# Two-layer transformer stack: where the ternary sums, the ternary conversion and the copies of v are done

### Which function is being tuned?

```python
# layer 0
xn = layernorm(x)
x = x + taylor_linear_attention(xn) + top1_moe(xn)        # 8 experts, 1024 -> 4096 -> 1024
# layer 1
xn = layernorm(x)
q, k, v = xn @ W_Q + b_Q, xn @ W_K + b_K, xn @ W_V + b_V  # 32 heads of 32; v has 64 per head
q, k = rotary(q), rotary(k)                               # 16 virtual keys are appended
z = softmax(mask(q @ k.T / sqrt(32))) @ v
def ternary(w):
    scale = max(mean(abs(w)), 1e-8)
    return clip(round(w / scale), -1, 1)
h = gelu(xn @ ternary(W1) + b1)                           # 1024 -> 4096
x = x + z @ W_O + h @ ternary(W2) + b2
```

### Which lines change?

The sums of absolute values are taken by ScalarE at the end of layer 0: 44 tiles ahead of its first square root of the second norm, 20 between its copies of `xnT`, through four buffers (`wsum`) loaded from its own queue. The thresholds are made before the first barrier. The first two `Wb` pieces are loaded from the queue of the gathers, behind gathers 5 and 9. Sine and cosine come as bfloat16 in one transfer on the other queue. In stage d the v items are copied out by ScalarE, and VectorE converts 36 tiles beside them through three buffers. The other 28 are converted in chunk 0's attention through six buffers, loaded and stored by SyncE ahead of the first feed-forward pieces and `xch`. The copy of `W_O` into bfloat16 moves from the v stage to the start of chunk 1.

```diff
+    wsum = at("wsum", (128, 4, 1024), F32, qk_off)
+    wabs = at("wabs", (128, 2, 1024), BF16, xs_off)
+    redc = at("redc", (128, 2, 32), F32, temps_end + 704)
...
     rt2 = put("rt2", (128, 512), BF16)
+    bv_r = put("bv_r", (1, 2048), BF16)
+    toutd = put("toutd", (128, 2, 1024), BF16)
     Wb = put("Wb", (128, 2, 8, 512), BF16)
-    bv_r = put("bv_r", (1, 2048), BF16)
-    bv_r_end = cur[0]
-
-    wring = at("wring", (128, 8, 1024), F32, baseA)
-    wabs = at("wabs", (128, 2, 1024), BF16, baseA + 32 * KB)
-
+    assert baseV + 20 * KB >= temps_end + 960
+
+    wbufd = at("wbufd", (128, 3, 1024), F32, baseV)
+    wbuf = at("wbuf", (128, 6, 1024), F32, base0 + 64 * KB + 512)
...
+            if t in (5, 9):
+                w = (t - 5) // 4
+                e.dma_start(out=Wb[:, w, :, :], in_=wqk1[w]).then_inc(s_wb[w], 16)
...
+        e.wait_ge(s_tot, 1)
+        e.matmul(bank[6][:, 0:2], lhsT=CFc("ones32"), rhs=tot[:], start=True, stop=True
+                 ).then_inc(s_totp, 1)
...
+        def sum_load(i):
+            n = i // 2
+            e.dma_start(out=wsum[:, i % 4, :], in_=(w1_1, w2_1)[i % 2][:, n * 1024:n * 1024 + 1024]
+                        ).then_inc(s_ws[i % 4], 16)
+
+        def sum_tile(i):
+            e.wait_ge(s_ws[i % 4], 16 * (i // 4 + 1))
+            if i >= 2:
+                e.wait_ge(s_abs, i - 1)
+            e.activation(wabs[:, i % 2, :], wsum[:, i % 4, :], ACT.Abs,
+                         accum_out=redc[:, i % 2, i // 2:i // 2 + 1]).then_inc(s_abs, 1)
+            if 1 <= i and i + 3 < 64:
+                e.wait_ge(s_abs, i)
+                sum_load(i + 3)
+
+        e.wait_ge(s_wp[63 % 4], 16 * (63 // 4 + 1))
+        for i in range(4):
+            sum_load(i)
+        for i in range(44):
+            sum_tile(i)
         norm(0)
         for i in range(NT):
+            for k in range(44 + 20 * i // 16, 44 + 20 * (i + 1) // 16):
+                sum_tile(k)
+            if i == NT - 1:
+                e.drain().then_inc(s_sums, 1)
...
+        e.wait_ge(s_sums, 1)
+        e.tensor_reduce(tot[:], redc[:], AX, OP.add).then_inc(s_tot, 1)
+        e.wait_ge(s_totp, 1)
+        e.tensor_scalar(out=thr[:], in0=bank[6][:, 0:2], scalar1=1.0 / (1024 * 4096),
+                        scalar2=1e-8, op0=OP.mult, op1=OP.max)
+        e.drain()
+        e.tensor_scalar(out=nthr[:], in0=thr[:], scalar1=-0.5, scalar2=None, op0=OP.mult)
+        e.drain()
+        e.tensor_scalar(out=thr[:], in0=thr[:], scalar1=0.5, scalar2=None, op0=OP.mult)
...
     def d_pool(e):
-        e.dma_start(out=b2r[:], in_=b2_1).then_inc(s_b2r, 16)
-        e.dma_start(out=sincos[:, 0, :], in_=sin_in).then_inc(s_sc, 16)
-        e.dma_start(out=sincos[:, 1, :], in_=cos_in).then_inc(s_sc, 16)
         e.dma_start(out=bv_r[:], in_=bv1).then_inc(s_bv, 16)
         e.dma_start(out=krot[:, :, T:T + VKV], in_=vk1, allow_slow_non_contiguous=True
                     ).then_inc(s_vk, 16)
-        for w in range(8):
+        e.wait_ge(s_vz, 1)
+        e.dma_start(out=v_ext[0:VKV, NT, :, 0:64], in_=vv1).then_inc(s_vv, 16)
+        for w in range(2, 8):
             if 2 <= w < 6:
                 e.wait_ge(s_qkp, 16 * (w - 1))
             if w >= 6:
                 e.wait_ge(s_vp, 16 * (w - 5))
             e.dma_start(out=Wb[:, w % 2, :, :], in_=wqk1[w]).then_inc(s_wb[w % 2], 16)
-        e.wait_ge(s_vz, 1)
-        e.dma_start(out=v_ext[0:VKV, NT, :, 0:64], in_=vv1).then_inc(s_vv, 16)
-        e.dma_start(out=wo_sc, in_=wof1).then_inc(s_wos, 16)
-
+
+    ND = 36
 
     def d_sync(e):
-        for i in range(64):
-            if i >= 8:
-                e.wait_ge(s_abs, i - 7)
-            n = i // 2
-            e.dma_start(out=wring[:, i % 8, :], in_=(w1_1, w2_1)[i % 2][:, n * 1024:n * 1024 + 1024]
-                        ).then_inc(s_ws[i % 8], 16)
+        def load(i):
+            n = i % 32
+            e.dma_start(out=wbufd[:, i % 3, :], in_=(w1_1, w2_1)[i // 32][:, n * 1024:n * 1024 + 1024]
+                        ).then_inc(s_tl[0][i % 3], 16)
+
+        e.dma_start(out=sincos[:].rearrange("p a t -> p (a t)"), in_=sc_in).then_inc(s_sc, 16)
         e.dma_start(out=xnsp, in_=xnT[:]).then_inc(s_xsp, 16)
         e.wait_ge(s_rot, 64)
-        tern_load(e, 0)
-        tern_load(e, 1)
-        e.dma_start(out=qsp, in_=qrot[:, 1:4, :, :]).then_inc(s_qs, 16)
-        for i in range(32):
-            tern_store(e, i)
-            if i < 30:
-                tern_load(e, i + 2)
+        for i in range(3):
+            load(i)
+        for i in range(ND):
+            n = i % 32
+            e.wait_ge(s_td, i + 1)
+            if i + 3 < ND:
+                load(i + 3)
+            e.dma_start(out=(w1t_sc, w2t_sc)[i // 32][:, n * 1024:n * 1024 + 1024], in_=toutd[:, i % 2, :]
+                        ).then_inc(s_ts[0][i % 2], 16)
+            if i == 8:
+                e.dma_start(out=qsp, in_=qrot[:, 1:4, :, :]).then_inc(s_qs, 16)
         e.wait_ge(s_xsp, 16)
         e.wait_ge(s_qs, 16)
-
-
-    def tern_load(e, i):
-        n = i % 32
-        if i >= 2:
-            e.wait_ge(s_td[i % 2], i // 2)
-        e.dma_start(out=wbuf[:, i % 2, :], in_=(w1_1, w2_1)[i // 32][:, n * 1024:n * 1024 + 1024]
-                    ).then_inc(s_tl[i // 32][i % 2], 16)
-
-    def tern_store(e, i):
-        n = i % 32
-        e.wait_ge(s_td[i % 2], i // 2 + 1)
-        e.dma_start(out=(w1t_sc, w2t_sc)[i // 32][:, n * 1024:n * 1024 + 1024], in_=tout[:, i % 2, :]
-                    ).then_inc(s_ts[i // 32][i % 2], 16)
-
-    def tern(e, i):
-        m = i // 32
-        e.wait_ge(s_tl[m][i % 2], 16 * (i % 32 // 2 + 1))
-        if i % 32 >= 2:
-            e.wait_ge(s_ts[m][i % 2], 16 * (i % 32 // 2))
-        elif i >= 32:
-            e.wait_ge(s_ts[0][i % 2], 16 * 16)
-        e.tensor_scalar(out=tout[:, i % 2, :], in0=wbuf[:, i % 2, :], scalar1=nthr[:, m:m + 1],
-                        scalar2=None, op0=OP.is_lt)
-        e.drain()
-        e.scalar_tensor_tensor(out=tout[:, i % 2, :], in0=wbuf[:, i % 2, :], scalar=thr[:, m:m + 1],
-                               in1=tout[:, i % 2, :], op0=OP.is_gt, op1=OP.subtract
-                               ).then_inc(s_td[i % 2], 1)
+        for k in range(2):
+            e.wait_ge(s_ts[0][k], 16 * (ND // 2))
+
+    def ternary(e, m, dst, src):
+        e.tensor_scalar(out=dst, in0=src, scalar1=nthr[:, m:m + 1], scalar2=None, op0=OP.is_lt)
+        e.drain()
+        e.scalar_tensor_tensor(out=dst, in0=src, scalar=thr[:, m:m + 1], in1=dst, op0=OP.is_gt,
+                               op1=OP.subtract).then_inc(s_td, 1)
...
             ins.then_inc(s_qkb, 1)
-            e.wait_ge(s_ws[p % 8], 16 * (p // 8 + 1))
-            if p >= 2:
-                e.wait_ge(s_abs, p - 1)
-            e.activation(wabs[:, p % 2, :], wring[:, p % 8, :], ACT.Abs,
-                         accum_out=redc[:, p % 2, p // 2:p // 2 + 1]).then_inc(s_abs, 1)
-        e.drain().then_inc(s_sums, 1)
+        for n in range(64):
+            w, i = 4 + n // 16, n % 16
+            e.wait_ge(s_vp, n + 1)
+            if n == 0:
+                e.wait_ge(s_vz, 1)
+            e.copy(v_ext[:, i, (w - 4) * 8:(w - 4) * 8 + 8, 0:64],
+                   bank[4 + n % 4].rearrange("p (h r) -> p h r", h=8)).then_inc(s_ve, 1)
 
     def d_vector(e):
-        e.wait_ge(s_sc, 32)
+        e.memset(v_ext[:, NT, :, :], 0.0)
+        e.memset(v_ext[:, 0:NT, :, 64:65], 1.0)
+        e.drain()
+        e.memset(v_ext[:, NT, :, 64:65], 1.0).then_inc(s_vz, 1)
+        e.wait_ge(s_sc, 16)
...
-        e.wait_ge(s_sums, 1)
-        e.tensor_reduce(tot[:], redc[:], AX, OP.add).then_inc(s_tot, 1)
-        e.memset(v_ext[:, NT, :, :], 0.0)
-        e.memset(v_ext[:, 0:NT, :, 64:65], 1.0)
-        e.drain()
-        e.memset(v_ext[:, NT, :, 64:65], 1.0).then_inc(s_vz, 1)
-        for n in range(64):
-            w, i = 4 + n // 16, n % 16
-            if n == 5:
-                e.wait_ge(s_totp, 1)
-                e.tensor_scalar(out=thr[:], in0=bank[0][:, 0:2], scalar1=1.0 / (1024 * 4096),
-                                scalar2=1e-8, op0=OP.mult, op1=OP.max)
-                e.drain()
-                e.tensor_scalar(out=nthr[:], in0=thr[:], scalar1=-0.5, scalar2=None, op0=OP.mult)
-                e.tensor_scalar(out=thr[:], in0=thr[:], scalar1=0.5, scalar2=None, op0=OP.mult)
-                e.drain().then_inc(s_thr, 1)
-            e.wait_ge(s_vp, n + 1)
-            e.tensor_copy(v_ext[:, i, (w - 4) * 8:(w - 4) * 8 + 8, 0:64],
-                          bank[4 + n % 4].rearrange("p (h r) -> p h r", h=8)).then_inc(s_ve, 1)
-            if n >= 6 and n % 2 == 0:
-                tern(e, (n - 6) // 2)
-        for i in range(29, 32):
-            tern(e, i)
+        for i in range(ND):
+            e.wait_ge(s_tl[0][i % 3], 16 * (i // 3 + 1))
+            if i >= 2:
+                e.wait_ge(s_ts[0][i % 2], 16 * (i // 2))
+            ternary(e, i // 32, toutd[:, i % 2, :], wbufd[:, i % 3, :])
...
+        def convert():
```

(81 more changed lines are left out.)

### What does the profiler show before the change?

The page is one execution under the profiler, slowest core; times in us unless marked ns, Lnnn a source line. Parts: engine busy times, 40 slices in busy tenths (PEclk is TensorE's granted clock), DMA queues, the critical chain, the costliest instruction groups (busy, mean ns, idle before and its releaser), DMA issues.

```text
span 2816.4 us, 47218 instructions; the slowest of 8 cores (2802.4 to 2816.4 us)
## 1 busy us (share of the span) xinstructions
PE 2291.8 (81%) x16756; PEld 1278.1 (45%) x16756; DVE 960.0 (34%) x1832; ACT 1149.8 (41%) x1936; POOL 421.6 (15%) x561
## 2 busy tenths in 40 slices
PE   3168988998988875299955576999999999999996
PEld 2057878887877761144321122333333333333342
DVE  5302221666200007377645554333222222212210
ACT  3132322322413300286002323774677747787610
POOL 0212221111111111000001222111111111100101
PEclk9579999999999985599976577999999999999998
DMA  9859999999898985699875258567855687755665
GB/s 247 187 109 169 167 180 164 176 167 174 164 173 147 172 214 169 189 268 311 213 165 181 90 174 268 164 162 196 234 162 161 169 242 187 181 161 159 182 198 139
DMA packets 162080, 516.60 MB, mean 183 GB/s; under 512 B 38576, under 2 KB 46896, under 8 KB 150976
## 3 DMA queue, kind: packets, MB, share of 16 engines
q0 software_dynamic: 59920, 224.11, 42.7%
q1 hardware_dynamic: 101216, 287.35, 33.6%
q10 hardware_dynamic: 720, 2.13, 0.3%
HBM read 1104.98 MB, written 97.52 MB: 427 GB/s over the span
## 4 chain that ended last, share of the span: by engine, by line
PE 58%; DMA 22%; issue 8%; DVE 5%; ACT 4%; DVEq 1%; SPq 1%; POOL 1%; ACTq 0%; POOLq 0%
DMA ring<-L_W,ov_i 11%; PE p L1494 9%; PE p L1469 8%; PE p L804 8%; PE p L815 7%; PE p L1569 7%; PE p L1447 6%; DMA wbuf<-L_W 4%; PE p L1120 3%; DMA ring<-L_W 3%; ACT expT L1587 3%; PE p L1523 3%; PE p L1138 2%; DVE expT L1610 1%; DMA xs<-xslot 1%
## 5 line engine op out<-in xcount | busy, mean ns | idle before, releaser
L1587 ACT ACTIVATE expT<-p,shcol 128x1024 bf16<-128x1024 f32 (+5 forms) x704 | 642.3, 929 | 273.4 <-PE p L1447 261.3
L1469 PE MATMUL p<-expT,v_ext 128*65 128x512 bf16 (+5 forms) x1408 | 379.9, 353 | 94.1 <-DVE expT L1610 83.8
L804 PE MATMUL p<-xTs,ring 128*128 128x128 bf16 x6144 | 379.6, 226 | 58.1 <-DMA ring<-L_W,ov_i 44.0
L815 PE MATMUL p<-ring,hT 128*128 128x256 bf16 x3072 | 366.4, 281 | 56.9 <-DMA ring<-L_W,ov_i 41.2
L804 PEld LDWEIGHTS p<-xTs,ring 128*128 128x128 bf16 x6144 | 369.8, 102 | 68.7 <-issue 64.1
L1494 PE MATMUL p<-wst 128*128 128x512 bf16 x1152 | 351.9, 386 | 6.7 <-DMA wst<-hsp 6.7
L815 PEld LDWEIGHTS p<-ring,hT 128*128 128x128 bf16 x3072 | 306.2, 101 | 110.3 <-issue 64.7
L1447 PE MATMUL p<-qrot,krot 32*128 32x512 bf16 (+5 forms) x1408 | 251.4, 354 | 15.0 <-SPq L323 11.3
L899 ACT ACTIVATE hT<-p,b1x 128x128 bf16<-128x128 f32 x512 | 146.1, 368 | 260.5 <-PE p L804 260.0
L1569 PE MATMUL p<-xch,wst 128*128 128x512 bf16 x1024 | 240.4, 388 | 7.4 <-ACT hst L1596 6.8
L1469 PEld LDWEIGHTS p<-expT,v_ext 128*65 128x65 bf16 (+1 forms) x1408 | 131.4, 114 | 247.9 <-issue 193.2
(11 more groups left out here) (223 smaller groups left out, 1923.8 us busy)
## 6 DMA issues: line engine op xcount, KB each, us to landing
ring<-L_W POOLq DMA_DIRECT2D x64, 2048.0 KB
wst<-w2t_sc SPq DMA_DIRECT2D x112, 512.0 KB, 4.2
wring<-L_W SPq DMA_DIRECT2D x64, 512.0 KB, 11.3
wst<-w1t_sc SPq DMA_DIRECT2D x64, 512.0 KB, 4.8
wst<-hsp SPq DMA_DIRECT2D x112, 256.0 KB, 4.7
wst<-wo_sc SPq DMA_DIRECT2D x56, 512.0 KB, 5.1
wbuf<-L_W SPq DMA_DIRECT2D x32, 512.0 KB, 4.6
wbuf<-L_W POOLq DMA_DIRECT2D x32, 512.0 KB, 5.2
```

The costliest lines, as they stand in the source:

```text
L804: ins = e.matmul(bank[n % 2][:, f * 128:f * 128 + 128], lhsT=ring[:, sl, c0:c0 + 128], rhs=xTs[:, j, a, :], start=(a == 0), stop=(a == 7))
L815: ins = e.matmul(bank[2 + n % 2][:, 0:256], lhsT=hT[:, j, f, :], rhs=ring[:, sl, f * 256:f * 256 + 256], start=(f == 0), stop=(f == 31))
L1469: ins = e.matmul(ps[0:65, k * 512 + lo:k * 512 + 512], lhsT=v_ext[0:rows, j, 2 * hp + k, :], rhs=expT[0:rows, n % 3, k, lo:512], start=(j ...
L1587: e.activation(expT[0:rows, n % 3, :, lo:512], pp[n % 2][0:rows, :].rearrange("p (k q) -> p k q", k=2)[:, :, lo:512], ACT.Exp, bias=eps_sh ...
```

### What were the times without the change?

| | us |
|---|---|
| median of 3 runs | 2832.98 (2830.76 to 2904.35) |
| the profiled execution, its own time | 2817.99 |
| its span (core 5, the slowest) | 2816.4 |
| last expert matmuls of layer 0 begin (chain of waits) | 1052.25 |
| first q/k matmuls | 1188.41 |
| first v matmuls | 1317.32 |
| first attention exponential on the chain, chunk 0 | 1505.91 |
| first feed-forward matmuls of chunk 0 | 1645.25 |
| first fill matmuls of chunk 1 | 1757.46 |
| from one v item's matmuls to the next, undisturbed | 2.15 |
| matmuls into the hidden layer (line 1569), all four chunks, busy | 240.4 |
| TensorE busy | 2291.8 (81%) |
| VectorE busy | 960.0 (34%) |
| ScalarE busy | 1149.8 (41%) |

### What was expected?

Limits in turn: transfers and VectorE (layer 0's end), TensorE (q/k, v), VectorE (chunk 0's attention), conversion (its feed-forward part). Terms +30 - 19 - 45 + 25 - 30 = -39 us gave about 2795 us, range 2755 to 2832.

### Faster or slower?

Change in run time: +2.0%.

| | before | changed |
|---|---|---|
| all runs, median us | 2834.46 (2830.76 to 2904.35, 4 runs) | 2953.98 (2888.44 to 3080.89, 4 runs) |
| the profiled execution, its own time | 2817.99 | 2888.44 |
| its span | 2816.4 (core 5) | 2886.9 (core 2) |
| ratio to before | 1 | 1.0198, 95% interval 1.0168 to 1.0227 |

The change made the kernel about 2% slower, 0.0198 x 2834 = 56 us. The interval reaches from just under 2% to just over it; measured once more, later, the ratio was 1.021 (1.0132 to 1.0288).

What follows compares the result with a forecast made beforehand.

Steps and rivals of the forecast that it cites:

- q/k starts 30 us later because 45 and 12 MB remain to be moved: End of layer 0: the sums' 33.5 MB stand before the norm; q/k starts near 1218 us, not 1188, 30 us later.
- The q/k items save 19 us, because the chain shows a wait of 16.20 us for a tile to sum: q/k items: a matmul's 16.20 us wait for the sums' tiles goes, nearly 19 us saved with its consequences.
- The v stage saves 45 us: v stage: buffers, spacing, ScalarE's v copies and the Wo copy's leaving cut 188 us to about 143, 45 saved.
- the forecast's case for a slower kernel: Layer 0's end and v stage: sum loads starve blocks and gathers, conversions run at transfers' pace; 2845 us; over 2% slower 0.07.
- Chunk 0's attention gets 25 us longer: Chunk 0's attention: 28 conversions instead of 16, each on a head pair's chain, add 12 x 2.05 = 25 us.
- Chunk 0's feed-forward part saves 30 us: Chunk 0's feed-forward part, 112 us: loses 16 conversions and their waits, gains starting time for late xch; about 30 us saved.

### Why was the prediction wrong?

Forecast was a kernel faster by 39 us; it became slower by about 56 us in the timed runs and by 69.5 us between the two profiled executions (mean of the cores). The main cause is where the sums' transfers were put: 33.5 MB went from the q/k items, where they had cost next to nothing (TensorE was busy for 168.29 of 170 us beside them), to the end of layer 0, where the gathers, the stores and the last expert blocks need the same engines and the next norm waits for 44 of the 64 tiles. In the q/k items the transfer engines' busy share fell from 0.93 to 0.28, unused. The q/k stage began 50.9 us later on the mean of the cores (14.3 before the last expert matmul, 36.6 behind it). With the sums put back beside the q/k items the whole kernel was at 1.001 of the one before, instead of 1.020. The second cause is the W_O copy moved to the start of chunk 1: with that alone moved elsewhere the ratio fell from 1.0198 to 1.0089, and chunk 0's feed-forward stage from 118.0 to 80.2 us. With both repaired and a third output buffer for the conversions of the v stage added, the kernel ran at 0.980.

Point by point, against the terms of the forecast:

- **q/k starts 30 us later because 45 and 12 MB remain to be moved.** The mechanism was right, the size was not: 50.9 us. The transfers alone were nearly right: the forecast had 185 us from 1027 us (its 45 MB at 348 GB/s make 129 us, not the 135 that it added); 59.63 MB took 201 us from 1039 us, at 297 GB/s with the engines 95% busy. What was left out is that the same loads slow the last expert blocks. The last expert matmul moved from 1054.3 to 1068.6 us, and the way from the start of the sixth-last expert item (32 matmuls each) to it took 38.7 us instead of 28.9. The first sum load reaches the queues 3.5 us behind that start, so 9.8 of the 14.3 us are the loads' doing, and the rest was there before any of them. Every other kernel agrees: 38.8 to 39.0 us in the three that load the sums' tiles there, 28.9 and 29.6 us in the two that do not, 31.9 us in the one that loads only four. ScalarE's arithmetic was not the matter: with all 64 activations kept in place and only their loads dropped, the way from the last expert matmul to q/k fell from 165.4 to 117.0 us. The Trainium skill's page "DMA: Bandwidth & Descriptors", section "Specifications", gives about 358 GB/s as what one core can take from HBM; an estimate by it would be 167 us for those 59.63 MB. The trace has 297 GB/s over that stretch, a sixth less, and the measurement decides.
- **The q/k items save 19 us, because the chain shows a wait of 16.20 us for a tile to sum.** This step failed outright: the saving was 0.7 us. The wait was on ScalarE's branch of the chain; TensorE was busy for 168.29 of the 170 us around it, so that there was nothing to save. The stage is 64 items at 1.94 us, 124 us, and it took 128.7 us with the sums and 128.0 without. TensorE's busy time in that stretch of the trace of before showed it. (In the changed kernel with the sums put back the stage took 133.1 us, so there they did cost 5.)
- **The v stage saves 45 us.** It saved 32.7. Of the reasons given (six buffers, wider spacing, v copied by ScalarE, the W_O copy moved away) the last is enough for all of it. The longest conversion wait of before, 36.13 us, fell beside that copy, which took 53.3 us in that stage with its queue at 73.6% of the engines' time, and TensorE stood 35.2 us there in the mean of the cores. Less that, the stage of before is 153.8 us, an estimate, since no run takes the copy out of the kernel before; the changed kernel's is 156.3. TensorE did run its 138 us undisturbed, but the 36 conversions took some 18 us more. The forecast gave this stage the six buffers of chunk 0; it has three for loads and two for results, and VectorE waited 66.5 us for stores and 8.4 us for loads. A third result buffer brought the stage from 156.3 to 138.5 us. The rate of the transfers, which the forecast's case for a slower kernel blamed, was no limit there: with the third buffer they ran at 250 GB/s and 0.82 of the engines' time.
- **Chunk 0's attention gets 25 us longer.** Right in its mechanism: a head pair with two conversions took 11.02 us and with one 9.00 us, 12 x 2.02 = 24 us. The stage grew by 39.1 us. Of that 10.04 us is the load of the first feed-forward weights, which the forecast had counted with the next stage, and some 5 us is the way to it: SyncE issues it only behind the last conversion, 7.7 us after the last exponential, where before the feed-forward matmuls began 0.8 us after it (2 us of this are the last conversion's, already counted).
- **Chunk 0's feed-forward part saves 30 us.** It cost 13.9. Its matmuls did run without the conversions: with the W_O copy elsewhere the stage took 80.2 us, 23.9 less than before, and with the 10 us load ahead of it that is a net 14. The forecast named the copy only as something that leaves the v stage, and put at nothing what it does where it lands: the first loads of chunk 1's fill stood beside it and one took 49.47 us on the chain, against 12.22 us before, with TensorE idle for 39.3 us. This omission is the largest single miss, 38 us. Its price could be read in the kernel before, where the same copy made the 36.13 us wait that the forecast counted as saved.

The terms as measured: +50.9 - 0.7 - 32.7 + 39.1 + 13.9 - 0.9 = +69.6, the difference of the two profiles. The case named for a slower kernel had the first loss in it and priced it well (30 us more at the end of layer 0), but not the copy.

What moving the conversions and the copies of v brought can be read once the W_O copy is out of chunk 1: -32.7 us in v, +39.1 in the attention, -23.9 in the feed-forward part, together 17.5 us gained. But the first of these has the copy's leaving in it, worth some 35 us by TensorE's wait. So the regrouping by itself gained nothing and probably lost some 18 us with two output buffers; with the third, which gives 17.8 us more, it comes out even. The gain of the kernel at 0.980 is then mostly that of a W_O copy in small pieces, some 35 us, and of the early `Wb` pieces, 20.9 us, less 6 us in q/k. This split is an estimate from the stages; only the third buffer, the copy and the sums were tried alone.

### What carries over to other kernels?

When work is moved to a stretch where an engine is idle, ask what its loads meet there: an engine can be free where the transfer queues are not, and a stage bound by TensorE hides loads that a stage bound by transfers does not. Ask of each transfer that is moved out of the way what it is moved in front of, and whether it is not the cause of the wait that is counted as a saving; a large copy goes in pieces into a stretch whose engines have room. And before a wait on the chain is counted as a saving, see whether the engine that sets the stage's pace was idle during it.

### What did the runs show of the hardware?

A large copy (from DRAM to DRAM, float32 to bfloat16, 4 MB written) starves loads issued beside it on another queue. From 1790 to 1820 us of the changed kernel (core 2), in the middle of the W_O copy (queue, kind: packets, MB, share of 16 engines):

```profile
q0 software_dynamic: 103, 3.38, 96.1%
q1 hardware_dynamic: 105, 0.30, 5.2%
```

The two queues moved the same number of packets, 103 and 105, but worked out over 16 engines and 30 us a packet of the copy took 4.5 us of an engine's time and one of the piece loads 0.24 us. Loads of 512 KB that land after 4.5 us in the median of the whole run took 49.5 us. The Trainium skill, page "DMA: Bandwidth & Descriptors", section "Queues, rings and completion order", says that each engine goes round the queues that have work, a whole packet at a time; the equal counts agree with that, since turns taken packet by packet leave little time to the queue with the short ones. The same copy in 16 pieces of 256 KB, one in each head pair of chunk 0's attention, landed after 4.6 us each in the median (core 3), and the attention took 180.5 us instead of 180.3.

The three queues together moved 297 GB/s over 201 us with the engines 95% busy; the kernel before moved 280 GB/s at 0.93 from 1200 to 1370 us, and 310 GB/s with the engines busy throughout from 1267 to 1337 us. On 8 cores about 300 GB/s is what full looked like over such stretches, and a stretch is priced well by adding its MB and dividing by that.
